# ScalarE computes the normalised x1 in place of GpSimd; zero rows below down's last 48; the last chunk's fifth tile whole; new orders of the instructions

## What was changed

`normed` moves from GpSimd's list to ScalarE's, with its semaphore. The slice of down's weights that holds its last 48 rows is multiplied by a column that is 1 in rows 0 to 47 and 0 below, and the early down product of these rows runs over all 128 partitions. In the last chunk's down product the fifth hidden tile is no longer split into a high and a low part: TensorE multiplies it whole (f32) once VectorE has written it. The lists of all four engines have new orders, in the early stage, the transition, the steady loop and the end.

```diff
+            def normed(b):                     # ScalarE
+                act.wait_ge(g_rs[1], b + 1)
+                need(act, g_x12, b)
+                need(act, a_z[2], b)
+                for t in range(TT):
+                    ins = act.activation(y[:, t], xs[:, b, t], ACT.Identity, bias=shift2[:, 0, t:t + 1], scale=scale2[:, 0, t:t + 1])
+                ins.then_inc(a_y, 1)
-            def normed(b):                     # GpSimd
-                pool.wait_ge(g_rs[1], b + 1)
-                need(pool, g_x12, b)
-                need(pool, a_z[2], b)
-                for t in range(TT):
-                    ins = pool.tensor_scalar(y[:, t], xs[:, b, t], scale2[:, 0, t:t + 1], shift2[:, 0, t:t + 1],
-                                             ALU.mult, ALU.add)
-                ins.then_inc(g_y, 1)
 def weight_hi(n):                              # ScalarE
+                if ORDER[n] == ("dn", IP - 1):
+                    act.wait_ge(g_rows, 2)
+                    split_hi(w_dr[:, FULL - 1], leaves[n % 2][:, 0, 0:C])
+                    act.activation(w_dr[:, FULL], leaves[n % 2][:, 0, C:], ACT.Identity, scale=rows[:, 0:1]).then_inc(a_whi, 1)
+                    return
 def down(s, c, it):                            # TensorE
                 for p in range(IP):
+                    if (s, c, p) == (1, NC - 1, IP - 1):
+                        pe.wait_ge(v_h[1], upto(IP, p, c + 1))
+                        q = SLOTS[TILES.index(("C", p))]
+                        whole((False, False), [(down_bank[1][:, t, :], hval[:, q, t * P:(t + 1) * P], w_dr[:, FULL - 1, :])
+                                               for t in range(TT)])
+                        pe.wait_ge(*lo_of("C", p, c + 1))
+                        continue
 def hidden_hi(tile, c, free):                  # ScalarE
-                    split_hi(hid[0][:, hid_pair(tile)], values)
+                    if (stage, c) == ("C", NC - 1):
+                        split_hi(hid[0][0:ILAST, hid_pair(tile).start + 1], values[0:ILAST, 1])
+                    else:
+                        split_hi(hid[0][:, hid_pair(tile)], values)
 def hidden_lo(tile, c):                        # GpSimd
-                    pool.tensor_tensor(hid[1][:, at], whole[:, 0], hid[0][:, at].bitcast(F32), ALU.subtract)
+                    if (stage, c) != ("C", NC - 1):
+                        pool.tensor_tensor(hid[1][:, at], whole[:, 0], hid[0][:, at].bitcast(F32), ALU.subtract)
 # order of ScalarE at the start
             leaves_of(1, (7, 6))
-            early_normalise(0)
             leaves_of(1, (5, 4))
             leaves_of(1, (3, 2))
+            early_normalise(0)
+            leaves_of(1, (1, 0))
+            weight_hi(0)
             early_z_hi(0)
+            leaves_of(2, (7, 6))
+            leaves_of(2, (5, 4))
             early_z_hi(1)
-            leaves_of(1, (1, 0))
             early_normalise(1)
-            leaves_of(2, (7, 6))
-            weight_hi(0)
...
 # order of VectorE at the start
-            early_z_lo(0)
-            early_z_lo(1)
-            take_mask(1, 0)
-            choose(0, 2)
+            take_mask(0, 1)
             choose(0, 1)
+            choose(0, 2)
+            constants()
+            bit(2)
+            take_mask(1, 0)
+            choose(1, 0)
             early_z_lo(0)
...
 # order of TensorE in the steady loop
                 ck(c, 1, it)
+                ck(c, 2, it)
                 transposes(3, f, z03_tok, (v_zl[3], f + 1))
-                ck(c, 2, it)
                 ck(c, 3, it)
                 cr(c)
                 gate_up(("C", 0), f, it)
                 cv(c, 0)
+                transposes(1, b + 1, z12_tok, (a_xn1, b + 2))
                 cv(c, 1)
-                transposes(1, b + 1, z12_tok, (a_xn1, b + 2))
...
```

More of the change, by code:

```diff
@@ L101, in build @@
         nupw = sb("nupw", [KC])
+        rows = sb("rows", [1])
         NT = QT // P
@@ L461, in early_down @@
                 whole((k == 0, k == KI - 1),
-                      [(acc[c][:, t, :], hid1[0:rows, k % 2, c * CT + t * P:c * CT + (t + 1) * P], w_dr[0:rows, k, :])
+                      [(acc[c][:, t, :], hid1[:, k % 2, c * CT + t * P:c * CT + (t + 1) * P], w_dr[:, k, :])
                        for t in range(TT)]).then_inc(p1_dn, 1)
@@ L633, in _ @@
             gate_up(("A", 0), 1, -2)
-            time_mix(0, 0)
             gate_up(("A", 1), 1, -2)
             gate_up(("A", 2), 1, -2)
+            time_mix(0, 0)
             transposes(0, 2, z03_tok, (v_zl[0], 3))
             time_mix(0, 1)
+            down(0, 1, -1)
             time_mix(0, 2)
-            down(0, 1, -1)
             gate_up(("A", 0), 2, -1)
+            transposes(1, 1, z12_tok, (a_xn1, 2))
             gate_up(("A", 1), 2, -1)
-            transposes(1, 1, z12_tok, (a_xn1, 2))
             gate_up(("A", 2), 2, -1)
+            transposes(0, 3, z03_tok, (v_zl[0], 4))
             att_out(0)
-            transposes(0, 3, z03_tok, (v_zl[0], 4))
             time_mix(1, 0)
             down(0, 2, 0)
+            time_mix(1, 1)
+            gate_up(("A", 0), 3, 0)
             transposes(2, 0, z12_tok, (a_xn2, 1))
-            time_mix(1, 1)
+            gate_up(("A", 1), 3, 0)
+            transposes(1, 2, z12_tok, (a_xn1, 3))
+            gate_up(("A", 2), 3, 0)
             time_mix(1, 2)
[L652 to L655, removed]
             cr(0)
             down(0, 3, 1)
+            ck(0, 0, 1)
             att_out(1)
-            ck(0, 0, 1)
+            ck(0, 1, 1)
+            ck(0, 2, 1)
             time_mix(2, 0)
-            ck(0, 1, 1)
+            cv(0, 0)
             transposes(2, 1, z12_tok, (a_xn2, 2))
-            ck(0, 2, 1)
+            ck(0, 3, 1)
             time_mix(2, 1)
-            ck(0, 3, 1)
-            cv(0, 0)
             cv(0, 1)
             cv(0, 2)
+            cv(0, 3)
             ck(1, 0, 2)
-            cv(0, 3)
             ck(1, 1, 2)
@@ L673, in _ @@
             ck(1, 2, 2)
+            ck(1, 3, 2)
+            transposes(3, 0, z03_tok, (v_zl[3], 1))
             cr(1)
-            transposes(3, 0, z03_tok, (v_zl[3], 1))
-            ck(1, 3, 2)
+            transposes(1, 3, z12_tok, (a_xn1, 4))
             gate_up(("C", 0), 0, 2)
+            cv(1, 0)
+            cv(1, 1)
             gate_up(("C", 1), 0, 2)
-            transposes(1, 3, z12_tok, (a_xn1, 4))
             gate_up(("C", 2), 0, 2)
-            cv(1, 0)
             att_out(2)
-            cv(1, 1)
             cv(1, 2)
@@ L689, in _ @@
             steady(6)
+            transposes(2, 6, z12_tok, (a_xn2, 7))
             time_mix(7, 0)
-            transposes(2, 6, z12_tok, (a_xn2, 7))
+            time_mix(7, 1)
             down(1, 4, 7)
+            time_mix(7, 2)
+            ck(6, 0, 7)
+            ck(6, 1, 7)
             transposes(3, 5, z03_tok, (v_zl[3], 6))
[L694 to L697, removed]
+            cr(6)
             ck(6, 2, 7)
-            cr(6)
             ck(6, 3, 7)
+            gate_up(("C", 0), 5, 7)
             cv(6, 0)
-            gate_up(("C", 0), 5, 7)
             att_out(7)
             gate_up(("C", 1), 5, 7)
+            cv(6, 1)
+            transposes(2, 7, z12_tok, (a_xn2, 8))
+            cv(6, 2)
             gate_up(("C", 2), 5, 7)
-            transposes(2, 7, z12_tok, (a_xn2, 8))
-            cv(6, 1)
-            cv(6, 2)
             cv(6, 3)
@@ L716, in _ @@
             cv(7, 0)
+            transposes(3, 6, z03_tok, (v_zl[3], 7))
             cv(7, 1)
-            transposes(3, 6, z03_tok, (v_zl[3], 7))
+            gate_up(("C", 0), 6, 8)
             cv(7, 2)
             cv(7, 3)
-            gate_up(("C", 0), 6, 8)
             gate_up(("C", 1), 6, 8)
@@ L976, in _ @@
             early_silu(2, 1)
+            weight_hi(4)
             leaves_of(6, (3, 2))
@@ L992, in _ @@
             leaves_of(8, (1, 0))
+            down_hi(0)
             early_silu(4, 1)
             early_silu(5, 0)
+            weight_hi(8)
+            early_silu(5, 1)
             split_late_raws(0, 1)
-            act.activation(warm[:], mhalf[:, 0:TT], ACT.Exp)
-            weight_hi(8)
-            down_hi(0)
             down_hi(1)
-            early_silu(5, 1)
+            normalise(0, 0, z03_tok, xs[:, EARLY + 0], [(p_t[0], 0)])
             split_late_raws(1, 2)
+            split_late_raws(2, 3)
@@ L1024, in _ @@
+            silu(("A", 0), 1, -2)
+            silu(("A", 1), 1, -2)
+            hidden_hi(("A", 0), 1, [(p1_dn, EARLY * KI), (p_dn[0], 1)])
+            split_late_raws(4, 5)
             hidden_hi(("A", 1), 1, [(p1_dn, EARLY * KI), (p_dn[0], 1)])
             silu(("A", 2), 1, -2)
+            act.activation(warm[:], mhalf[:, 0:TT], ACT.Exp)
+            hidden_hi(("A", 2), 1, [(p1_dn, EARLY * KI), (p_dn[0], 1)])
+            z_hi(0, 2, 0)
             wkv_exps(0, 0)
-            z_hi(0, 2, 0)
@@ L1072, in _ @@
             wkv_exps(2, 1)
+            normed(2)
             relu(1, 0, 2)
@@ L1409, in steady @@
```

(184 more changed lines are left out.)

202 lines of the change are left out of this document (94 added, 108 removed).

## The program it belongs to

```python
def ffn(x):                                  # I = 688, lut has 16 entries
    gate, up = x @ lut[gate_idx].T, x @ lut[up_idx].T
    return (silu(gate) * up) @ lut[down_idx].T
def rwkv(x):
    xn = layer_norm(x, ln1_w, ln1_b); xx = time_shift(xn)
    k, v, r = ((xn * m + xx * (1 - m)) @ W.T for m, W in ((tmk, Wk), (tmv, Wv), (tmr, Wr)))
    x = x + (sigmoid(r) * wkv(time_decay, time_first, k, v)) @ Wo.T
    xn2 = layer_norm(x, ln2_w, ln2_b); xx2 = time_shift(xn2)
    ck, cr = (xn2 * m + xx2 * (1 - m) for m in (cmk, cmr))
    return x + sigmoid(cr @ Wcr.T) * (square(relu(ck @ Wck.T)) @ Wcv.T)
x = x + 0.5 * ffn(layernorm(x))
x = x + rwkv(layernorm(x))                   # the inner x is the normalised x1
x = x + 0.5 * ffn(layernorm(x))
```

## Where the time went without the edit

| | before |
|---|---|
| time, median of 3 runs | 413.2 us (413.1 to 413.87) |
| the profiled execution's time, span | 412.37 us, 410.6 us |
| TensorE busy | 376.8 us, 92% of the span |
| VectorE busy | 328.1 us, 80% |
| ScalarE busy | 285.9 us, 70% |
| GpSimd busy | 206.4 us, 50% |

### One profiled run, no edit

How to read it: one execution, slowest core, us unless ns; L and a number is a source line. 1 busy time by engine, 2 the same in 40 slices (tenths; PEclk the granted TensorE clock), 3 DMA queues, 4 the chain that set the end, 5 groups by cost and what they waited for, 6 DMA issues and landing times. The chain is left out here.

```text
span 410.6 us, 7550 instructions
## 1 busy us (share of the span) xinstructions
PE 376.8 (92%) x2644; PEld 349.8 (85%) x2644; DVE 328.1 (80%) x586; ACT 285.9 (70%) x514; POOL 206.4 (50%) x284
## 2 busy tenths in 40 slices
PE   0287899998989999999999999999999999999996
PEld 0165788688988989999999999999999999999995
DVE  3999999635789989988989998998998999673422
ACT  5999997945686874874777686586497496536322
POOL 5400000596844563394567649539547555835333
PEclk9999999999999999999999999999999999999999
DMA  7910001120000000000000000000000000000000
GB/s 204 290 47 1 2 0 66 64 77 3 2 0 2 0 2 1 2 2 0 2 26 2 2 26 2 2 26 2 0 15 15 0 2 26 2 2 26 2 27 26
DMA packets 10245, 10.21 MB, mean 25 GB/s; under 512 B 1456, under 2 KB 8800, under 8 KB 10208
## 3 DMA queue, kind: packets, MB, share of 16 engines
q1 hardware_dynamic: 10208, 9.74, 7.5%
HBM read 7.64 MB, written 2.10 MB: 24 GB/s over the span
## 5 line engine op out<-in xcount | busy, mean ns | idle before, releaser
L1768 POOL TENSOR_TENSOR hid_lo<-hval,hid_hi 128x512 fp32r<-128x512 f32 x56 | 75.1, 1347 | 45.6 <-ACT hid_hi L734 45.5
L397 PE MATMUL gu<-z_hi,w_gu_hi 128*128 128x256 f32 (+1 forms) x264 | 68.0, 289 | 2.4 <-issue 1.2
L397 PE MATMUL gu<-z_hi,w_gu_lo 128*128 128x256 f32 (+1 forms) x264 | 65.1, 278 | 0.0
L734 ACT CAST hid_hi<-hval 128x512 fp32r<-128x512 f32 x68 | 41.8, 618 | 30.1 <-DVE hval L1250 21.2
L397 PEld LDWEIGHTS gu<-z_hi,w_gu_hi 128*128 128x128 f32 (+1 forms) x264 | 49.3, 187 | 3.4 <-issue 1.6
L744 ACT ACTIVATE leaf<-bits,lutb,lutd 128x512 f32<-128x512 int32 (+1 forms) x69 | 48.7, 776 | 3.4 <-DVE bits L1161 3.3
L397 PEld LDWEIGHTS gu<-z_hi,w_gu_lo 128*128 128x128 f32 (+1 forms) x264 | 49.3, 187 | 0.3
L397 PE MATMUL gu<-z_lo,w_gu_hi 128*128 128x256 f32 (+1 forms) x264 | 44.2, 278 | 0.1
L397 PEld LDWEIGHTS gu<-z_lo,w_gu_hi 128*128 128x128 f32 (+1 forms) x264 | 36.3, 187 | 0.3 <-DVE z_lo L1154 0.3
L397 PE MATMUL gu<-cmk_hi,w_ck_hi 128*128 128x256 f32 x128 | 35.1, 307 | 0.0
L1260 DVE TENSOR_TENSOR hval<-sil,gu 128x512 f32<-128x512 f32 x32 | 21.6, 678 | 13.9 <-POOL hid_lo L1768 9.9
(11 more groups left out here) (197 smaller groups left out, 1144.6 us busy)
## 6 DMA issues: line engine op xcount, KB each, us to landing
out<-xs SPq DMA_DIRECT2D x8, 256.0 KB, 2.1
w_sq<-in_square SPq DMA_DIRECT2D x5, 256.0 KB, 4.0
xs<-in_x SPq DMA_DIRECT2D x2, 512.0 KB, 4.9
xs<-in_x SPq DMA_DIRECT2D x4, 256.0 KB, 5.4
raw_ck<-in_wck SPq DMA_DIRECT2D x2, 512.0 KB, 4.3
raw_cv<-in_wcv SPq DMA_DIRECT2D x4, 256.0 KB, 3.6
idx_gu<-in_gate SPq DMA_DIRECT2D x5, 128.0 KB, 3.7
idx_gu<-in_up SPq DMA_DIRECT2D x5, 128.0 KB, 4.8
```

The lines of the kernel that those rows point to most:

```text
L397: mm = pe.matmul(o, l, m, start=first, stop=last, skip_group_check=True)
L734: return act.copy(dst, src)
L1768: pool.tensor_tensor(hid[1][:, hid_pair(tile)], whole, hid[0][:, hid_pair(tile)].bitcast(F32), ALU.subtract).then_inc(lo_of(stage, p, 1)[0 ...
```

## On the chip

Run time went up by 0.57%.

The changed kernel takes 415.75 us (median of 6 runs, 415.03 to 416.08), the kernel before 413.52 us beside it (412.31 to 414.18). The ratio is 1.0057, 95% interval 1.0042 to 1.0072: slower by 2.2 us. The range of the prediction ended at 415.2 us.

A forecast was written before the change was run, and what follows sets the result against it. The prediction took TensorE to bound the steady chunks and summed -1.4 (end), +1.0 (start) and -0.8 (stages behind it), with 0 for the steady loop, to -1.2 us: 412.0 us, range 409.8 to 415.2 us.

The forecast's parts named there:

- The steady loop at 0: Steady chunks: TensorE, busy 79.94 of 80 us, is the bound; moves between other engines can only lose; priced at 0.
- ScalarE's price of 0.59 us: Normalised x1 on ScalarE: 0.59 us per instruction, two per chunk, 9.4 us over eight chunks, held by its 20 idle us.
- The start at +1.0: Early stage: second transposes begin 3 to 3.5 us later; shorter later waits leave about 1 us of the delay.
- The strongest way to a slower end: ScalarE and VectorE, full until 60 us, absorb nothing of the 3.5 us late start; only the tail gains 1.4: 415.3 us.
- The end at -1.4: Kernel's end: fifth tile whole takes GpSimd's 0.78 us stretch and two 0.50 us matmuls off the path; ScalarE rounds half: -1.4 us.
- The stages behind the start at -0.8: Stages behind the start: their reordering may give back about 0.8 us.

## Review

### Why the prediction was wrong

The prediction summed four terms to -1.2 us: 0 for the steady loop, -1.4 at the end, +1.0 at the start, -0.8 for the stages behind it. Measured is +2.2 us.

**The steady loop at 0: the step that failed.** The prediction read that TensorE was busy 79.94 of 80 us there, took it for the bound, concluded that moves between the other engines "can only lose", and then gave the loss no term. The new orders lost 2.4 us in three iterations (33.0 us each before, 33.8 after). That is the main cause of the outcome: with the lists of the loop put back in their old order, and the rest of the change kept, the kernel took 412.75 us, a ratio to before of 1.0001, against 1.0057. With the disturbance by the shifted buffers (below) removed from both, the same two kernels stand at 0.9950 and 1.0033, so the orders of the loop cost 3.4 us.

A busy engine says nothing of how near its inputs come to being late. In the kernel before, the transposes of the next x1 started 0.05 us after their input was ready, which is what TensorE takes where it waits too; in the later iterations they came 0.2 us late or more, and no busy share shows it. So the old loop had no slack here, and the other half of the step, that nothing could gain, was wrong as well. With the old orders, x1 on ScalarE and the buffers 128 bytes later instead of 32, an iteration took 32.70 us instead of 33.0: GpSimd, free of x1, makes the scale and shift earlier, and the transposes' input is ready 0.87 us before they start (253.39 and 254.26 in the second iteration).

The change moves these transposes one product of the channel mix (cv; 1.36 us, half of the 2.72 us of a pair) ahead in TensorE's list, and brings the input only some 0.45 us earlier within the iteration (16.78 us behind the iteration's mark, the tail product, where it was 17.23); TensorE waits 0.58 us at 221.09. But this wait is not the cause by itself. With the transposes alone put back, it went, and VectorE's product of the last layer's first hidden tile, which the change has behind the difference and the mixes of the next x1, made TensorE wait 0.4 us instead (415.16 us, no gain). With that tile put ahead as well the waits were gone from three iterations of the loop, and another came right behind it (414.13 us). The runs show these links one by one. That they form one chain, over GpSimd's scale and shift, ScalarE's normalisation, the transposes, the mixes and the tile, longer than TensorE's own work, is inferred from a wait that moves when one link is mended while the iteration keeps its length.

**ScalarE's price of 0.59 us: right, and it cost nothing.** The instruction took 0.593 us. With the old orders of the loop and x1 on ScalarE the kernel ran as fast as before (1.0001). Put back on GpSimd within the new orders, x1 made it 420.88 us.

**The start at +1.0: its delay right, what survives of it wrong.** The second transposes began 3.16 us later, inside the 3 to 3.5 us forecast. Nothing of it survived: with the early stage in its old order the ratio was 1.0057 again. TensorE's idle time between 40 and 60 us, 1.38 us before, fell to 0.04. The strongest way to a slower end that the prediction named, that nothing of the late start would be absorbed (415.3 us), comes near the measured time by luck: all of it was absorbed.

**The end at -1.4: right in kind, too large.** The subtraction on GpSimd and the two matmuls left the path, and ScalarE's rounding shrank from 0.62 to 0.41 us. From the tail product of the chunk before the last to that of the last, 12.74 us became 11.83: 0.91 us gained. The two matmuls were worth 0.35 us from start to start, not the 0.50 that their row shows, and with the wider buffer the gain was 1.1 us.

**The zeroed rows: no term.** The prediction gave the early down product over all 128 rows no price. It gained: eight products, four of them over 48 rows before, took 1.72 us from start to start instead of 2.12, some 1.6 us over four chunks by estimate. TensorE left the early stage 1.49 us earlier (single traces; kernels with the same early stage differ by up to 0.9 us there).

**The stages behind the start at -0.8: they lost.** Of these 1.49 us TensorE had 0.95 left at the end of the first layer, and it lost 1.09 more between there and the steady loop: 1.6 us lost where 0.8 were to be gained. With the wider buffer the two stretches lost 0.1 and 0.9 us.

**Not seen: the buffers.** The zeroing of the rows needs a column, and its buffer of 4 bytes moved every later buffer by 32 bytes. Made 128 bytes wide, with nothing else changed, it made the kernel 1.0 us faster (1.0057 to 1.0033), and 2.1 us faster with the loop in its old order, where TensorE has no wait in it (1.0001 to 0.9950). The prediction took a new column for free.

So two costs stood against gains of about 2.1 us (0.9950 is the change with both removed): the orders of the loop and, in part hidden behind them, the shifted buffers. By the marks of the kernel with both removed, it is 0.65 us ahead of the kernel before at the end of the first layer, where the zeroed rows count, and gains 0.84 us in three iterations of the loop and 1.09 us at the end; between the first layer and the loop it loses 0.90.

### What to carry to other kernels

Where one engine is busy all of the time, read for each of its inputs how long before its use it was ready, in every iteration, and compare that with the same distance where the engine waits: 0.05 us was no slack at all here, and a reordering must not touch such a place without moving the input too. When a wait vanishes after one list was mended and the time stays, look for the next wait in the same iteration and compare periods by a mark, not by the list of waits or the busy share. And look at the addresses of all buffers after adding a small one; pad it, as here.

### What the runs showed of the hardware

Buffers that start 32 bytes later, and not 128, made TensorE's products slower: 24 products on the hidden tiles took 2.80 us instead of 2.74, and the busy time of the whole kernel was 377.4 instead of 373.6 us, 1% more, with the granted clock at 1.00 (the level of 2.4 GHz) in the loops of both. It was not the neighbour that writes x1: with x1 on GpSimd the 24 products took 2.80 us as well. The Trainium skill, "SBUF — State Buffer", section "Operand start alignment", states that an fp32 operand may start at any multiple of 4 bytes, as a rule of what is legal; the shifted buffers keep to it, and the runs here put a price of up to 2.1 us on a start that is legal. The same page, section "Who interferes with whom", states that TensorE never waits for another engine's SBUF access; that the products kept their 2.80 us when x1 changed engines agrees with it.

Which operand is slowed, the one that moves, the loaded one or another engine's, these runs don't tell. The weights lie ahead of the new buffer and did not shift. The down products, which load hidden tiles of the same buffers and move the weights, did not become slower: 3.63 us a chunk with the small buffer, 3.65 with the wide one, 3.66 before. This points to the operand that moves, and no run tests it alone.

Eight products in a row took 1.72 us with all of them over 128 rows, and 2.12 us with four over 48 rows among them, by the traces of the changed kernel and the one before. The fewer rows did not make the eight cheaper.
